# The last batch's feed-forward, split between the joining stage and the memory stage

### What does this kernel compute?

```python
# feed-forward, here for the 4 row tiles of the last batch (x: 512 x 256)
xn = layernorm(x)
hidden = silu(xn @ W1.T) * (xn @ W3.T)        # 512 x 1024: "gate" and "up" products
x = x + layernorm(hidden @ W2.T)              # the "rows"

# memory attention: K, V from the normed memory (256 x 128), 8 heads, per head h
G1[h] = Wq[h] @ K[h].T;  G2[h] = V[h] @ K[h].T;  G3[h] = V[h] @ Wo[h]
# per tile of 128 rows: 3 steps of scores, entmax-1.5 by Newton passes, weights; then the output
s = xn @ G1        # first step, later w @ G2
w = entmax15(s)
x = x + layernorm(w @ G3)
```

### What was edited?

The gates stay in `join_block`, written straight to `hidden`; the 8 up products (`f_up`, slots 0 to 7), the multiplications (`f_hide`) and the 4 tiles of rows (`f_rows`, `f_stats_out`, `f_out`, slots 8, 9, 14, 15) go into the slots of `memory_block`, where they use the PSUM bank OUT, which is free until the first output in slot 10. The spare matmuls are left out of those slots. The feed-forward's buffers must now live on into the memory stage, so the experts' weights share their memory, and their loads wait until the last of the four tiles is done.

```diff
 join_block
-            def pair(j):
+            def gate_of(j):
                 hs = slice(j * P, (j + 1) * P)
-                if j >= 2:
-                    pe.wait_ge(gate_ready, j - 1)
+                if j >= 4:
+                    pe.wait_ge(gate_ready, j - 3)
                 for k in range(KD):
-                    last = pe.matmul(bank[F_GATE + j % 2][:], w1[:, k, hs], f_xnT[:, k, :], start=k == 0, stop=k == KD - 1)
+                    last = pe.matmul(bank[F_GATE + j % 4][:], w1[:, k, hs], f_xnT[:, k, :], start=k == 0, stop=k == KD - 1)
                 last.then_inc(gate_done, 1)
-                if j >= 2:
-                    pe.wait_ge(hidden_ready, j - 1)
-                for k in range(KD):
-                    last = pe.matmul(bank[F_UP + j % 2][:], w3[:, k, hs], f_xnT[:, k, :], start=k == 0, stop=k == KD - 1)
-                last.then_inc(up_done, 1)
...
-            for j in range(4, HT):
-                pair(j)
-                product(2 * j - 8)
-                product(2 * j - 7)
-            for t in range(TPB):
-                f_rows(t)
-                product(8 + 2 * t)
-                product(9 + 2 * t)
-            for n in range(16, len(products)):
+            for j in range(5, HT):
+                gate_of(j)
+                product(2 * j - 10)
+                product(2 * j - 9)
+            for n in range(6, len(products)):
                 product(n)
 memory_block
+F_UP_AT = tuple(range(HT))
+F_ROWS_AT = (8, 9, 14, 15)
         def _(sp):
+            sp.wait_ge(f_x_ready, TPB)
             for name in LOAD_MOE:
...
+            def f_hide(s):
+                if s in F_UP_AT:
+                    j = F_UP_AT.index(s)
+                    dve.wait_ge(f_up_done, j + 1)
+                    dve.tensor_tensor(hidden[j], bank[:, OUT, :], hidden[j], ALU.mult).then_inc(f_hidden_ready, 1)
...
                 take_moments(Unit(n - 6), 3, 0)
+                f_hide(n - 6)
+                f_stats_out(n - 6)
                 tile_stats(Unit(n + 4))
...
                 out_norm(Unit(n - 8))
+                f_out(n - 6)
...
                 out_rstd(Unit(n - 7))
+                f_out_rstd(n - 5)
...
-                    for _ in range(0 if a.m and Unit(a.m - 1).last else WARM[p]):
+                    for _ in range(0 if a.m and Unit(a.m - 1).last or a.m + 1 in F_UP_AT + F_ROWS_AT else WARM[p]):
                         pe.matmul(bank[:, TB + p % 2, 0:NMEM], ident[:], G1[:, 0, 0, :], start=True, stop=True)
...
+            def f_up(s):
+                if s in F_UP_AT:
+                    j = F_UP_AT.index(s)
+                    if j:
+                        pe.wait_ge(f_hidden_ready, j)
+                    for k in range(KD):
+                        last = pe.matmul(bank[:, OUT, :], w3[:, k, j * P:(j + 1) * P], f_xnT[:, k, :], start=k == 0,
+                                         stop=k == KD - 1)
+                    last.then_inc(f_up_done, 1)
+
+            def f_rows(s):
+                if s in F_ROWS_AT:
...
+                    for j in range(HT):
+                        last = pe.matmul(bank[:, OUT, 0:D], hidden[j][:, t * P:(t + 1) * P], w2h[:, j, :], start=j == 0,
+                                         stop=j == HT - 1)
+                    last.then_inc(f_o_done, 1)
...
             for n in range(FIRST_SLOT, LAST_SLOT + 1):
                 score(Unit(n + 2), 0, 1, 2, 3)
+                f_up(n)
+                f_rows(n)
                 output(Unit(n - 2), 0, 1)
```

More of the change, by code:

```diff
@@ L903, in join_block @@
 def join_block(nc, T):
-    X, ident, vec, w1, w3, fly, G1, G2, G3 = (T[n] for n in ("X", "ident", "vec", "w1", "w3", "fly", "G1", "G2", "G3"))
+    X, ident, vec, w1, fly, G1, G2, G3 = (T[n] for n in ("X", "ident", "vec", "w1", "fly", "G1", "G2", "G3"))
     memory, wq, wk, wv, wo = (T[n] for n in ("memory", "wq", "wk", "wv", "wo"))
[L911 to L914, removed]
+    xn, f_stats, f_mv, f_var_eps, f_rstd, f_xnT, half = (T[n] for n in (
+        "m_xn", "f_stats", "f_mv", "f_var_eps", "f_rstd", "f_xnT", "f_hidden"))
     col = lambda name: vec[:, VEC[name][0]:VEC[name][1]]
@@ L924, in join_block @@
         bank = [ctx.enter_context(nc.psum_tensor(f"w_bank{i}", [P, 512], F32)) for i in range(8)]
-        F_GATE, F_UP, KEYS, VALUES, G_AT = 0, 2, 4, 6, 4
+        F_GATE, KEYS, VALUES, G_AT = 0, 4, 6, 4
         stats = sb("w_stats", [P, KN, 6])
@@ L942, in join_block @@
             sem("j_" + n) for n in ("f_mv_ready", "f_rstd_ready", "f_xn_ready", "f_xnT_in_psum", "f_xnT_ready"))
-        gate_done, up_done, gate_ready, hidden_ready, o_done, omv_ready, ors_ready, x_ready = (
-            sem("j_" + n) for n in ("gate_done", "up_done", "gate_ready", "hidden_ready", "o_done", "omv_ready", "ors_ready",
-                                    "x_ready"))
+        gate_done, gate_ready = sem("j_gate_done"), sem("j_gate_ready")
         products = [(G, h) for h in range(NHM) for G in (G1, G2, G3)]
@@ L954, in g_bank @@
             return G_AT + n % 4
-        def out_bank(t):
-            return t
         @block.vector
@@ L992, in memory_rows @@
                 dve.tensor_scalar(beta[:], beta[:], 0.5, None, ALU.mult).then_inc(half_beta, 1)
[L994 to L997, removed]
             def memory_values(j):
@@ L1006, in product @@
                 dve.tensor_copy(G[:, h, :, :], bank[g_bank(n)][:]).then_inc(dve_out, 1)
[L1008 to L1017, removed]
             f_row_stats()
@@ L1022, in _ @@
             memory_rows()
[L1023 to L1032, removed]
-            for t in range(TPB):
[L1034 to L1037, removed]
+            for j in range(NHM // 2):
+                memory_values(j)
+            for n in range(1, len(products), 2):
                 product(n)
@@ L1050, in _ @@
             pool.tensor_tensor(rstd[:], var_eps[:], half_neg[:, 0:KN], ALU.pow).then_inc(rstd_ready, 1)
[L1051 to L1055, removed]
         @block.scalar
@@ L1069, in open_gate @@
                 act.wait_ge(gate_done, j + 1)
-                if j >= 2:
-                    act.wait_ge(hidden_ready, j - 1)
-                act.activation(act_gate[:, j % 2, :], bank[F_GATE + j % 2][:], ACT.Silu).then_inc(gate_ready, 1)
+                act.activation(hidden[j], bank[F_GATE + j % 4][:], ACT.Silu).then_inc(gate_ready, 1)
             def product(n):
@@ L1087, in _ @@
             open_gate(0)
+            open_gate(1)
             memory_keys(0)
-            open_gate(1)
+            open_gate(2)
             memory_keys(1)
-            open_gate(2)
+            open_gate(3)
             memory_keys(2)
-            open_gate(3)
+            open_gate(4)
             memory_keys(3)
-            for j in range(4, HT):
-                product(2 * j - 8)
+            for j in range(5, HT):
                 open_gate(j)
-            for n in range(8, len(products), 2):
+                product(2 * j - 10)
+            for n in range(6, len(products), 2):
                 product(n)
@@ L1140, in product @@
                 last.then_inc(g_done, 1)
[L1142 to L1149, removed]
             pe.wait_ge(f_xn_ready, 1)
@@ L1160, in _ @@
             pe.wait_ge(f_xnT_ready, 1)
-            pair(0)
+            gate_of(0)
+            gate_of(1)
             pe.wait_ge(mnT_ready, 1)
             keys_and_values(0)
-            pair(1)
+            gate_of(2)
             keys_and_values(1)
-            pair(2)
+            gate_of(3)
             keys_and_values(2)
-            pair(3)
+            gate_of(4)
             keys_and_values(3)
-            for j in range(4, HT):
-                pair(j)
-                product(2 * j - 8)
-                product(2 * j - 7)
-            for t in range(TPB):
-                f_rows(t)
-                product(8 + 2 * t)
-                product(9 + 2 * t)
-            for n in range(16, len(products)):
+            for j in range(5, HT):
+                gate_of(j)
+                product(2 * j - 10)
+                product(2 * j - 9)
+            for n in range(6, len(products)):
                 product(n)
@@ L1202, in __init__ @@
         self.first, self.last = self.step == 0, self.step == STEPS - 1
+LAST_UNITS = [m for m in range(UNITS) if Unit(m).last]
 def memory_block(nc, T, dram):
     X, ident, vec, G1, G2, G3 = (T[n] for n in ("X", "ident", "vec", "G1", "G2", "G3"))
+    w3, w2h, fly, half, f_xnT, f_ostats, f_omv, f_ove, f_ors, f_onorm = (T[n] for n in (
+        "w3", "w2", "fly", "f_hidden", "f_xnT", "f_ostats", "f_omv", "f_ove", "f_ors", "f_onorm"))
+    f_first = (B - 1) * TPB
+    fly_s = fly.rearrange("p (j two) d -> p j (two d)", two=2)
+    hidden = [fly_s[:, j, :] if j < HT // 2 else half[:, j - HT // 2, :] for j in range(HT)]
     col = lambda name, k: vec[:, VEC[name][0] + k:VEC[name][0] + k + 1]
@@ L1268, in memory_block @@
         out_done, ostats_ready, ors_ready, x_ready = (sem(n) for n in ("out_done", "ostats_ready", "ors_ready", "x_ready"))
```

(75 more changed lines are left out.)

### What did one profiled run look like?

The page is one execution under the profiler, slowest core; times in us unless marked ns, Lnnn a source line. Parts: engine busy times, 40 slices in busy tenths (PEclk is TensorE's granted clock), DMA queues, the critical chain, the costliest instruction groups (busy, mean ns, idle before and its releaser), DMA issues. The chain is left out here.

```text
span 1819.4 us, 25815 instructions
## 1 busy us (share of the span) xinstructions
PE 1564.8 (86%) x7434; PEld 1099.6 (60%) x7434; DVE 1361.7 (75%) x3568; ACT 1150.3 (63%) x2769; POOL 756.4 (42%) x2049
## 2 busy tenths in 40 slices
PE   5799999999857788887997789877779999999987
PEld 2545657465646667766776678666645556555554
DVE  6665757572359999999999999999644566766646
ACT  3333342412148999899998998899547565665630
POOL 3514224140136776777667776777410101001000
PEclk9799999998988989989998999899889999999989
DMA  5000000000110000000000000000000000000000
GB/s 230 1 1 1 1 1 1 1 1 0 55 57 1 1 1 1 1 1 1 1 1 1 1 1 1 1 1 1 1 0 1 1 1 1 1 13 1 13 1 23
DMA packets 6716, 19.21 MB, mean 11 GB/s; under 512 B 1072, under 2 KB 4144, under 8 KB 5296
## 3 DMA queue, kind: packets, MB, share of 16 engines
q1 hardware_dynamic: 6576, 17.58, 2.6%
HBM read 15.48 MB, written 2.10 MB: 10 GB/s over the span
## 5 line engine op out<-in xcount | busy, mean ns | idle before, releaser
L1361 DVE BATCH_NORM_STATS2 r_moments<-mem_arena 128x6 f32<-128x512 f32 x576 | 382.7, 683 | 4.4 <-ACT mem_arena L1649 4.3
L1649 ACT ACTIVATE mem_arena<-mem_arena,r_shift 128x256 f32<-128x256 f32 x792 | 351.2, 513 | 33.1 <-POOL r_shift L1554 33.1
L1717 PE MATMUL r_bank<-arena,r_wT 128*128 128x256 f32 x1024 | 228.4, 381 | 7.5 <-ACT mem_arena L1649 5.8
L1717 PEld LDWEIGHTS r_bank<-arena,r_wT 128*128 128x128 f32 x1024 | 192.0, 190 | 37.9 <-issue 13.1
L1734 PE MATMUL r_bank<-ident,mem_arena 128*128 128x128 f32 x576 | 107.9, 323 | 90.2 <-DVE mem_arena L1377 89.5
L1734 PEld LDWEIGHTS r_bank<-ident,mem_arena 128*128 128x128 f32 x576 | 81.9, 166 | 127.2 <-DVE mem_arena L1377 97.2
L1325 DVE MAX8 r_top<-r_bank 128x8 f32<-128x256 f32 x384 | 144.2, 416 | 14.5 <-PE r_bank L1717 14.0
L2275 ACT ACTIVATE arena<-arena,e_NM 128x512 f32<-128x512 f32 (+3 forms) x256 | 134.4, 559 | 29.2 <-DVE e_NM L1963 29.2
L1717 PE MATMUL r_bank<-arena,r_xnT 128*128 128x256 f32 x512 | 120.8, 396 | 19.9 <-ACT mem_arena L1649 19.1
L1963 DVE CUSTOM_DVE_ANT_0 arena<-e_banks,mask_q 128x512 f32<-128x512 f32 (+3 forms) x256 | 110.2, 485 | 29.7 <-PE e_banks L2480 29.3
L1361 DVE BATCH_NORM_STATS2 r_moments<-r_u 128x6 f32<-128x512 f32 x192 | 129.2, 684 | 2.8 <-ACT r_u L1649 2.6
(11 more groups left out here) (332 smaller groups left out, 3366.2 us busy)
## 6 DMA issues: line engine op xcount, KB each, us to landing
w<-in_w SPq DMA_DIRECT2D x3, 1024.0 KB, 14.3
out_x<-X SPq DMA_DIRECT2D x4, 512.0 KB, 2.9
X<-in_x SPq DMA_DIRECT2D x1, 1536.0 KB, 10.7
w_in<-in_w_in SPq DMA_DIRECT2D x1, 1156.0 KB, 6.5
mem_arena<-in_wq SPq DMA_DIRECT2D x1, 1024.0 KB, 17.1
mem_arena<-in_wo SPq DMA_DIRECT2D x1, 1024.0 KB, 20.9
gate<-in_gate SPq DMA_DIRECT2D x1, 1024.0 KB, 7.6
up<-in_up SPq DMA_DIRECT2D x1, 1024.0 KB, 9.6
```

Of the source, the lines that this page charges most:

```text
L1361: last = dve.bn_stats(moments[:, a.lane, 2 * p:2 * p + 2, :].rearrange("p two c -> p (two c)"), u[a.lane][:, 2 * p:2 * p + 2, :].rearrange ...
L1649: last = act.activation(u[a.lane][:, h, :], u[a.lane][:, h, :] if k else scores[:, h, :], ACT.Relu, bias=shift[:, a.lane, h:h + 1])
L1717: last = pe.matmul(scores[:, h, :], lhs, (G1 if a.first else G2)[:, h, i, :], start=i == 0, stop=i == 1)
```

### What were the times without the change?

| what | value |
|---|---|
| median of 3 runs | 1821.33 us (1820.55 to 1825.54) |
| the profiled execution's own time | 1821.18 us |
| its span in the trace | 1819.4 us |
| busy over the span: TensorE / VectorE / ScalarE / GpSimd | 86% / 75% / 63% / 42% |
| VectorE, share of its time busy, stretch of 565 to 695 us (memory stage) | 94 to 100% in each 10 us |
| VectorE, mean of one: moments (L1361, 576 times) | 683 ns |
| VectorE, 128x256 normalisation out of PSUM (L333) / addition to X (L336), of an earlier batch | 0.51 / 0.43 us |
| DMA, stretch of 495 to 505 us (experts' weights) | 98% busy, 344 GB/s |

### What happened to the run time?

New time over old: 0.9952, so close to no change.

The changed kernel takes 1812.99 us (median of 4, 1812.48 to 1815.56) against 1821.42 us for the kernel before (median of 4, 1820.55 to 1825.54); the ratio is 0.9952, with a 95% interval of 0.9934 to 0.9970. It is faster, by 8.4 us, about half of the 16.3 us that were forecast, and the time lies outside the range of 1799 to 1812 us.

The account below looks back on a forecast made before the run. The prediction took TensorE to bound the joining stage and VectorE the memory stage: 1821.3 - 29 (joining stage) + 10.5 (VectorE's added work) + 2 (waits and the weights' load) = 1805 us, between 1799 and 1812 us.

Parts of the forecast that it names:

- The joining stage is bound by TensorE and loses 29 us: Joining stage: without 8 up products (13.8 us), 4 tiles of rows (14 us) and a 1.38 us wait, about 29 us less.
- The moved TensorE work falls into idle time: Memory stage: TensorE idles 2.92 us ahead of the transposes, so the moved work was counted as free.
- The memory stage is bound by VectorE: Memory stage: VectorE busy 9.85 of 10 us; of 11.8 us of added work about 10.5 us are paid.
- 2 us go to waits: Memory stage: 2 us added for VectorE's and GpSimd's waits in four slots and for the weights' load.
- The way to the other side: Memory stage: 12 guest slots delayed 2.5 us each, not 1, giving about 1822 us; chance 0.05 within 0.3%, 0.02 slower.
- The sum of 1805 us: Whole kernel: 1821.3 - 29 + 10.5 + 2 = 1805 us, with a chance of 0.93 of faster by over 0.3%.

### Why was the prediction half right?

The memory stage runs 48 units, each one step of the attention for a tile of 128 rows, and the change put the last batch's up products, multiplications and rows as guests beside the first 19 of them.

**The main cause of the miss** is the 11 sets of four spare matmuls (matmuls whose result nobody reads) that the change took out of TensorE's slots. With them put back and nothing else touched, the kernel takes 1801.6 us instead of 1813.0; with the same ones taken out of the kernel before, where nothing was moved, it takes 1834.5 instead of 1820.7 us. With the guest work and the spares together TensorE's granted clock is 1.00 throughout a unit that has guests, and it was 0.89 in most units of the kernel before; with the guests but without the spares it is 0.80 on average: it falls to its half among the transposes, and the next unit's 32 score matmuls, which start the chain of every unit, take 8.1 to 9.7 us instead of 7.1. The late transposes are slow too (eight in 2.08 us, where the last four took 0.60 us with the spares between them); no run tells apart how much of a unit's added time is theirs and how much the scores'.

- *The joining stage is bound by TensorE and loses 29 us.* Right: from its first transpose to the first maximum of the memory stage it went from 86.9 to 57.8 us, 29.1 us less, and TensorE stayed back to back.
- *The moved TensorE work falls into idle time, the spare matmuls that go were about as long as an up product, and so it is free.* This is the step that failed. The up products did cost nothing by themselves: with the multiplications cut to 8 of 512 columns and the spares back, units with an up product follow each other at 15.8 us, as in the kernel before (15.7 to 16.0 us), where there were none. But the two kinds of work are not alike in where they stand, even if they are alike in length. An up product runs as one block directly behind the scores, when the clock is full anyway (1.00 in the 1.7 us in which one ran); the spares stand one ahead of each four transposes, in the time in which TensorE waits for VectorE's and GpSimd's weights. Taking the spares away left only transposes and gaps of 0.7 to 1.4 us ahead of the scores. In the Trainium skill, the page "TensorE: Matmul & The Clock Gate", section "What's actually happening", has two clock states, with the half rate as the default and recent activity as what releases it; the trace agrees, with 0.50 and 1.00 as the levels. The same page's section "Part 4: PE-mode transpose" says that transposes don't count as busy in the way of matmuls; that fits the 0.66 of the stretch of transposes after against 1.00 in the like stretch with spares in it, but no run here tells the transposes' kind apart from the gaps between them.
- *The memory stage is bound by VectorE, so its 11.8 us of added work cost 10.5 us, and 2 us go to waits.* As a price it came near: with all spares back, units 0 to 19 take 319.3 us against 309.3 us before, 10.0 us more. Of that, 1.4 us lie in units 1 to 3, where VectorE is not full and where the same code varies by 2 us between traces; from unit 3 on it is 8.6 us for what was moved, and cutting the multiplications short gives back 2.2 us of it. VectorE was not full everywhere either: two of the eight multiplications fell beside units in which the kernel before had it busy 15.15 of 15.7 us, and they cost nothing. It did not hold for the kernel as it was changed, where the same 19 units took 22.0 us more and VectorE had 0.8 to 2.4 us of room in each of units 5 to 10 (busy 16.40 of 17.5 us in one): there the chain that the slow scores start set the pace. The 2 us for waits were not needed: no multiplication waited for its product, and the load of the experts' weights, 0.89 of the DMA engines busy in the unit's stretch, cost nothing: with all spares back the unit beside the same load (0.90 of the DMA engines busy) took 15.7 us, as before.
- *The way to the other side, slots late by 2.5 us each through late products and a lower clock without the spares.* The lower clock was the right mechanism, and it was named, but as a remote case that would have to eat the whole gain; putting the spares back gained 12.0 us over the first 19 units, about 1 us for each of the 12 slots with guest work, and late products played no part. The sum of 1805 us held nothing for it, and so the range of 1799 to 1812 us ended 1 us below what was measured. That the miss of the range is no larger is partly luck: the wait of 2 us that wasn't needed and the overestimate of VectorE's price made up for some of it.

### What carries over to other kernels?

Matmuls whose result nobody reads are not free room for other work: before replacing them, look at what stands directly behind them and at which clock it starts, not at whether the newcomer is as long. Put the newcomer where the filler stood (which no run here tried), or keep the filler; here keeping it was worth 11.4 us, more than the whole measured gain of the change (19.1 us against the kernel before with the filler kept, 8.4 us without). When a stage lengthens and its bounding engine has room in it, the bound has moved; look for the instruction of unchanged shape and number whose duration grew.

### What did the runs show that was not expected?

- Leaving out the spares cost more where nothing came in their place (14.4 us from unit 3 to 19 in the kernel before) than where up products and rows did (12.2 us). The two losses do not add up with VectorE's work: without spares the units 4 to 7 follow at 17.1 to 17.5 us in either kernel, with them at 15.7 to 16.1 us where nothing was moved and at 16.3 us with the guest work. So the guest work adds 6.4 us from unit 3 to 19 with the spares out (279.4 against 273.0 us) and 8.6 us with them in: where the slow chain sets the pace, VectorE has room for a part of it.
- With the spares out, cutting the multiplications from 512 to 8 columns, on another engine, went with shorter scores on TensorE in units 8 to 10: 8.5 to 8.6 us instead of 8.9 to 9.7. Unit 13 followed more slowly in turn, at 18.7 instead of 17.2 us. There is one trace of each kernel, so it isn't shown that the shorter multiplications did this.
- The stage ahead has the same code in all seven kernels, and the first transpose behind it began at 411.2 to 415.8 us in their profiled executions. A difference of 3 us in the total is no more than that. Inside the memory stage the steps of units 1 to 3 vary too: the two kernels without moved work have the same instructions there and take 50.8 and 52.8 us. Once the stage is full and the spares are in, the pace is steady: two kernels with the same code from unit 3 to unit 10 took 113.1 us each.
